# Copying the preceding tile's bank, and scoring the fourth batch of a block ahead of the messages

## The chip, the cores and the metric

The kernel runs on one core of one Trainium2 chip. The metric is the device time of one execution in microseconds, the median of the runs shown. A core has five engines with queues of their own: TensorE (PE in the rows, its weight loads PEld), VectorE (DVE), ScalarE (ACT), GpSimd (POOL) and SyncE (SP). They meet only at semaphores: an instruction waits until a count is reached, and adds to a count when it is done.

## What is computed

The reference is a chain of four parts over 6250 nodes and 100000 edges, sorted by their destination node: two layers of graph attention with a small network behind them, a dense mixture of experts, a second graph network, and a routed mixture of experts. The change touches the attention alone:

```
q = h @ Wq;  k = h @ Wk;  v = h @ Wv              # 8 heads of 32
e = sum(q[dst] * k[src], axis=-1) / sqrt(32)      # an edge's score for each head
m = segment_max(e, dst)
a = exp(e - m[dst]);  z = segment_sum(a, dst)
agg = segment_sum(v[src] * a / (z[dst] + 1e-9), dst)
out = agg @ Wo
```

## The kernel before

**Tiles, items, batches, blocks.** Nodes lie in 49 tiles of 128. Edges are cut into 832 *items* of 128 edges, each with one node tile. A *batch* is 4 items, a *block* 4 batches, a *round* 3 blocks. The kernel passes once over all 52 blocks of a layer, with a running maximum that is carried from block to block. The function `attention` (L937) writes one program for each engine, in which `rounds` (L920) runs `phase(i, k)` for every block: round 0 and the last rounds are written out, those between are one hardware loop whose body is three blocks. The order of each engine's work is the order of the statements in its `phase`.

**One batch.** GpSimd gathers the k and v rows of its edges from memory (L967). TensorE spreads two tables (`node_distance` L1087, `edge_distance` L1094), which ScalarE turns into 0/1 matrices (`node_hot` L1010, `edge_hot` L1016). `expand` (L1103, two halves of two items) multiplies one of them with the tile's q rows, so that each edge has its q in the first four PSUM banks. VectorE's `score` is a product with k (L1223) and a sum over each head (L1228). `message` (L1237) multiplies v by the weights. `add_up` (L1118) multiplies the other 0/1 matrix with the messages and adds the result into the PSUM bank of the item's node tile.

**One block.** When its four batches are scored, TensorE transposes the scores (`turn_scores` L1128), ScalarE takes them out of PSUM (`take_scores` L1033), and VectorE finds segment maxima (`local_max` L1254). Then `turn_ends` (L1132) on TensorE, `carry` on VectorE (L1264 to L1272), `carry_columns` (L1138) on TensorE, `merge` on VectorE (L1278 to L1283), `weigh` on ScalarE (L1038, L1039), `turn_weights` on TensorE (L1144 to L1148), `put_weights` on ScalarE (L1045, L1048), `rescale_sums` on VectorE (L1290), and then the block's messages can be made. Between these links VectorE scores the four batches of the *next* block, 4k+4 to 4k+7.

**The sums of the tiles.** Three PSUM banks hold the sums of three neighbouring node tiles. Edges are sorted, so a tile's items follow each other. After every item TensorE zeroes one column of the bank of the *next* tile (L1120), so that the first sum into it starts afresh. ScalarE's `keep` copies the item's bank to SBUF after every item (L1027), since it isn't known ahead which item is a tile's last. The bank and row of an item are read from a table into registers of each engine (`places_of` L906): rows of q, bank of the tile, bank of the next tile. Copies and sums go by half batches: `keep` waits until two items are summed, `add_up` of a half waits (`need(pe, copied, ...)`) until the copies of all earlier halves are done. In between, TensorE's `phase` puts half an `expand`.

**Order around the change.** In a block's `phase`, with q = 0 to 3, TensorE adds up batch g = 4k+q-2 and expands batch u = 4k+q+5. ScalarE does `node_hot`, `edge_hot`, then `keep(g)`, and stages indices for GpSimd's gathers at q = 1 and 3. VectorE ends its phase with messages 4k and 4k+1, `score` of 4k+7, messages 4k+2 and 4k+3; its next phase begins with a wait for `take_scores`.

## Time and profile before

| what | value |
|---|---|
| median of 3 runs (lowest, highest) | 6584.65 us (6556.1, 6599.15) |
| the profiled execution's own time | 6544.67 us |
| its span in the trace | 6542.9 us |
| PE, DVE, ACT, POOL busy | 70%, 61%, 31%, 43% of the span |
| the two attention layers, us from the span's start | about 347 to 1722 and 2001 to 3365 |

The median lies 40 us above the profiled execution. The span is from the first to the last instruction; the execution's time has 1.8 us more around it. The two attention layers take 2739 of the 6543 us. The chain that ended last is not of use here: it reaches back only into the last stage of the program. So the loop over blocks is read by its waits and by its timeline.

### The profile page before, as it was taken

How to read it: one execution, taken by the hardware profiler on the slowest of the kernel's cores; microseconds unless marked ns; L12 is line 12 of the kernel's file. 1: busy time of each engine (PE TensorE's matmuls, PEld its weight loads, DVE VectorE, ACT ScalarE, POOL GpSimd, SP SyncE). 2: the span in 40 equal slices, each digit the busy share in tenths (PEclk: the TensorE clock that was granted, in tenths of full speed). 3: DMA queues.
4: the chain of work that ended last, by engine and by line, in shares of the span. 5: the costliest groups of instructions: out<-in, count | busy, mean ns of one | idle time of the engine just before them, and what ended most of it. 6: DMA issues, size and time to landing. Idle time of an engine off the chain costs nothing. (4 is left out here: it accounts for less than half of the span.)

```text
span 6542.9 us, 104165 instructions
## 1 busy us (share of the span) xinstructions
PE 4595.6 (70%) x23436; PEld 3457.5 (53%) x23437; DVE 3985.9 (61%) x7269; ACT 1997.0 (31%) x4726; POOL 2832.8 (43%) x2898
## 2 busy tenths in 40 slices
PE   0678888888778888888876949655556555348990
PEld 0555555555565666666656949643334433315660
DVE  4667777777576777777656656796444445722332
ACT  0134444444323444444424323320000000313440
POOL 0066666666106666666600010004777776060116
PEclk9999999999889999999888979887777776559995
DMA  5465555555236666665530020002333333022113
GB/s 93 136 189 164 163 163 171 165 164 167 84 109 189 172 169 169 173 169 167 161 103 16 0 94 6 2 29 76 104 104 103 103 105 86 27 90 80 61 56 118
DMA packets 351851, 736.53 MB, mean 113 GB/s; under 512 B 74621, under 2 KB 192897, under 8 KB 351566
## 3 DMA queue, kind: packets, MB, share of 16 engines
q0 software_dynamic: 189824, 588.23, 31.5%
q1 hardware_dynamic: 161870, 146.69, 7.8%
q14 instruction: 118, 0.97, 0.1%
q8 instruction: 39, 0.64, 0.0%
HBM read 634.25 MB, written 100.43 MB: 112 GB/s over the span
## 5 line engine op out<-in xcount | busy, mean ns | idle before, releaser
L967 POOL DMA_INDIRECT rows_a<-kv_scratch,att_idx x848 | 854.6, 1008 | 1096.0 <-issue 563.9
L728 POOL DMA_INDIRECT rows_a<-k_scratch,sage_sum_idx x832 | 799.7, 961 | 855.9 <-issue 850.0
L1027 ACT ACTIVATE attention_rows_b<-ps x1664 | 649.3, 390 | 1366.2 <-PE ps L1120 1237.9
L967 POOL DMA_INDIRECT rows_c<-kv_scratch,att_idx x816 | 877.4, 1075 | 417.9 <-issue 247.1
L1103 PE MATMUL ps<-attention_rows_b,att_work 128*128 x3328 | 925.4, 408 | 72.4 <-issue 60.3
L1435 PE MATMUL ps<-rows_a 128*128 128x258 f32 x1664 | 614.9, 534 | 467.5 <-DMA rows_a<-k_scratch,sage_sum_idx 309.4
L1435 PEld LDWEIGHTS ps<-rows_a 128*128 128x128 f32 x1664 | 421.7, 265 | 660.5 <-DVE sage_rows_b L1413 417.2
L1118 PE MATMUL ps<-rows_a,att_work 128*128 128x264 f32 x1696 | 572.5, 455 | 211.0 <-ACT attention_rows_b L1027 165.0
L1103 PEld LDWEIGHTS ps<-attention_rows_b,att_work 128*128 128x128 f32 x3328 | 608.4, 201 | 184.7 <-issue 92.1
L1413 DVE TENSOR_TENSOR sage_rows_b<-sage_rows_b,ps 128x258 f32 x832 | 353.1, 424 | 566.0 <-PE ps L1435 370.5
L1118 PE MATMUL ps<-rows_c,att_work 128*128 128x264 f32 x1632 | 540.2, 448 | 147.8 <-ACT attention_rows_b L1027 119.1
L1228 DVE TENSOR_REDUCE att_work<-att_work 128x32 f32<-128x1024 f32 x416 | 508.2, 1222 | 14.3
L1118 PEld LDWEIGHTS ps<-rows_a,att_work 128*128 128x128 f32 x1696 | 273.0, 201 | 382.5 <-issue 327.1
L1118 PEld LDWEIGHTS ps<-rows_c,att_work 128*128 128x128 f32 x1632 | 257.6, 198 | 292.3 <-issue 241.0
L1223 DVE TENSOR_TENSOR att_work<-ps,rows_a 128x1024 f32<-128x1024 f32 x212 | 259.4, 1224 | 248.8 <-PE ps L1103 241.3
L712 ACT ACTIVATE sage_sum_idx<-src_idx 128x8 uint32 (+1 forms) x106 | 22.0, 208 | 1055.4 <-PE ps L1435 1040.4
L1223 DVE TENSOR_TENSOR att_work<-ps,rows_c 128x1024 f32<-128x1024 f32 x204 | 249.4, 1222 | 135.3 <-PE ps L1103 128.8
L1010 ACT ACTIVATE att_work<-ps,att_one_col 128x512 f32<-128x512 f32 x416 | 284.4, 684 | 115.7 <-PE ps L1087 71.8
L1619 ACT ACTIVATE ffn_raw<-ps,ffn_b 128x256 f32<-128x256 f32 x400 | 190.0, 475 | 370.0 <-PE ps L569 367.8
L1016 ACT ACTIVATE att_work<-ps,att_one_col 128x512 f32<-128x512 f32 x416 | 284.1, 683 | 5.8 <-PE ps L1094 5.8
L1120 PE MATMUL ps<-att_zeros 128*128 128x1 bf16 x1664 | 283.6, 170 | 0.0
L1237 DVE TENSOR_TENSOR rows_a<-rows_a 128x1024 f32<-128x1024 f32 x212 | 249.0, 1217 | 0.0
(395 smaller groups left out, 9304.4 us busy)
## 6 DMA issues: line engine op xcount, KB each, us to landing
kv_scratch<-rows_c SPq DMA_DIRECT2D x100, 256.0 KB
rows_a<-kv_scratch,att_idx POOLq DMA_INDIRECT x848, 3.7
slot_in<-rows_c SPq DMA_DIRECT2D x1, 13568.0 KB
rows_a<-slot_in SPq DMA_DIRECT2D x106, 128.0 KB
slot_out<-rows_a POOLq DMA_DIRECT2D x106, 128.0 KB
rows_a<-k_scratch,sage_sum_idx POOLq DMA_INDIRECT x832, 2.8
rows_c<-kv_scratch,att_idx POOLq DMA_INDIRECT x816, 3.7
h_scratch<-rows_a SPq DMA_DIRECT2D x2, 6400.0 KB
```

What stands on the lines that cost most here:

```text
L728: pool.indirect_dma_start(ring[:, slot, 0:D], None, table, bass.IndirectOffsetOnAxis(ap=idx[:, slot:slot + 1], axis=0)).then_inc(landed[sl ...
L967: pool.indirect_dma_start(r.halves[h][:, u, 0:KV], None, c.kv_dram[:, :], bass.IndirectOffsetOnAxis(ap=idx[:, slot:slot + 1], axis=0)).the ...
L1010: a.activation(r.st[n % 2].rearrange("p i n -> p (i n)"), c.ps[:, ST_PS:ST_PS + 512], ACT.Relu, bias=c.one_col[:, 0:1], scale=-1.0).then_i ...
L1016: a.activation(r.s[n % 2].rearrange("p i n -> p (i n)"), c.ps[:, S_PS:S_PS + 512], ACT.Relu, bias=c.one_col[:, 0:1], scale=-1.0).then_inc( ...
L1027: a.activation(c.rows_b[:, bass.ds(at[u], QW)], c.ps[:, bass.ds(in_bank(c, at[BATCH + u]), QW)], ACT.Copy).then_inc(copied, 1)
L1103: mm = pe.matmul(c.ps[:, u * D:(u + 1) * D], r.st[n % 2][:, u, :], c.rows_b[:, QW:][:, bass.ds(at[u], D)], start=True, stop=True)
L1118: pe.matmul(c.ps[:, bass.ds(in_bank(c, at[u]), QW)], r.s[n % 2][:, u, :], rows[:, u, D:SLOT], start=False, stop=True, skip_group_check=True)
L1120: mm = pe.matmul(c.ps[:, bass.ds(in_bank(c, at[BATCH + u]), 1)], c.zeros[:, :], c.zeros[:, 0:1], start=True, stop=True)
L1223: v.tensor_tensor(r.prod.rearrange("p (i n) -> p i n", i=BATCH), c.ps[:, 0:BATCH * D].rearrange("p (i n) -> p i n", i=BATCH), r.batch(n)[: ...
L1228: v.tensor_reduce(r.score[n // 4 % ROUND].rearrange("p (h i) -> p i h", h=H)[:, j:j + BATCH, :], r.prod.rearrange("p (i h k) -> p i h k", ...
L1413: v.tensor_tensor(to, to, ps, ALU.add).then_inc(added, 1)
L1435: mm = pe.matmul(c.ps[:, to:to + nw], s_buf[:, q, u, :], rhs, start=True, stop=True)
```

## The change

The bank that ScalarE copies at an item is no longer the item's own but that of the tile before it. The table gets a fourth kind, the bank of the preceding tile, and the sums of tile t-1 land at row offset t. So the copy of item j needs the sums of the items before j, and not of j. Waits go by item: `summed` counts items, the copy of item j waits for j sums, and the zeroing behind item j's sum waits for j copies. `add_up` takes its four items in one go, without an `expand` half in between, and in TensorE's `phase` the batches 4k and 4k+1 are both added up at the end of q = 3, behind `turn_scores` of the next block and the last `expand`. ScalarE takes the scores at q = 2, ahead of `keep(4k)`. VectorE scores batch 4k+7 ahead of all four messages. One copy of the last tile's bank is added at the end of a layer, and a third pass over the bank table when tables are made.

```diff
-                for k in range(2):
+                for k in range(3):
                     do(v.memset(bank_step[:, k, 2 - k::3], -1024.0))
                     do(v.tensor_tensor(moved, past, bc(bank_step[:, k].unsqueeze(1), [P, IC, NODE_TILES]), ALU.mult))
                     do(v.tensor_reduce(bank[:, k], moved, AX.X, ALU.add))
...
-                    for k in range(2):
+                    for k in range(3):
                         sp.dma_start(c.room_dram[k].rearrange("(c p) -> p c", p=P), bank_i[:, k]).then_inc(written, 16)
...
-                for k in range(2):
-                    do(v.tensor_copy(places[:, :, 1 + k], bank_rows[:, k, 0:ITEMS].rearrange("p (b u) -> p b u", u=BATCH)))
+                for k, to in enumerate((2, 3, 1)):
+                    do(v.tensor_copy(places[:, :, to], bank_rows[:, k, 0:ITEMS].rearrange("p (b u) -> p b u", u=BATCH)))
...
@@ ScalarE
                 def stage(g, n):
-                    need(a, summed, 4 * g - 20)
+                    need(a, summed, 8 * g - 40)
...
                 def edge_hot(b, n):
                     a.wait_ge(s_spread, b + 1)
-                    need(a, summed, 2 * b - 2)
+                    need(a, summed, 4 * b - 4)
...
-                def keep(b, between=None):
+                def keep(b):
                     at = places_of(a, c, b, 0, 2)
-                    for half in range(2):
-                        if half and between is not None:
-                            take_scores(between)
-                        a.wait_ge(summed, 2 * b + half + 1)
-                        for u in (2 * half, 2 * half + 1):
-                            need(a, copied, b * BATCH + u)
-                            a.activation(c.rows_b[:, bass.ds(at[u], QW)], c.ps[:, bass.ds(in_bank(c, at[BATCH + u]), QW)],
-                                         ACT.Copy).then_inc(copied, 1)
+                    for u in range(BATCH):
+                        need(a, summed, b * BATCH + u)
+                        need(a, copied, b * BATCH + u)
+                        a.activation(c.rows_b[:, bass.ds(at[u], QW)], c.ps[:, bass.ds(in_bank(c, at[BATCH + u]), QW)],
+                                     ACT.Copy).then_inc(copied, 1)
...
                             put_weights(blk, k)
+                        if q == 2 and within(i, ROUND, k + 1, 0, BLOCKS):
+                            take_scores(blk + 1)
                         if sums:
-                            keep(g, blk + 1 if q == 3 and within(i, ROUND, k + 1, 0, BLOCKS) else None)
+                            keep(g)
...
@@ TensorE
-                def add_up(i, n, at, half):
+                def add_up(i, n):
                     b = i * RB + n
-                    need(pe, copied, b * 4 + 2 * half)
-                    if half == 0:
-                        pe.wait_ge(s_ready, b + 1)
-                        pe.wait_ge(messages, b + 1)
-                        if n % 4 == 0:
-                            need(pe, rescaled, i * 2 * ROUND + n // 4 * 2)
+                    at = places_of(pe, c, b, 2, 2)
+                    pe.wait_ge(s_ready, b + 1)
+                    pe.wait_ge(messages, b + 1)
+                    if n % 4 == 0:
+                        need(pe, rescaled, i * 2 * ROUND + n // 4 * 2)
                     rows = r.batch(n)
-                    for u in (2 * half, 2 * half + 1):
+                    for u in range(BATCH):
                         pe.matmul(c.ps[:, bass.ds(in_bank(c, at[u]), QW)], r.s[n % 2][:, u, :], rows[:, u, D:SLOT],
-                                  start=False, stop=True, skip_group_check=True)
-                        mm = pe.matmul(c.ps[:, bass.ds(in_bank(c, at[BATCH + u]), 1)], c.zeros[:, :], c.zeros[:, 0:1],
-                                       start=True, stop=True)
-                    mm.then_inc(summed, 1)
+                                  start=False, stop=True, skip_group_check=True).then_inc(summed, 1)
+                        need(pe, copied, b * BATCH + u)
+                        pe.matmul(c.ps[:, bass.ds(in_bank(c, at[BATCH + u]), 1)], c.zeros[:, :], c.zeros[:, 0:1],
+                                  start=True, stop=True)
...
                     for q in range(4):
...
-                        if q != 3:
-                            spread(q)
+                        spread(q)
                         if q == 2:
                             turn_weights(blk)
-                        if sums:
-                            at_sum = places_of(pe, c, i * RB + g, 1, 2)
-                        if ahead:
-                            at_q = places_of(pe, c, i * RB + u, 0, 1)
-                        if q == 2 and ahead:
-                            expand(i, u, at_q, 0)
-                            expand(i, u, at_q, 1)
-                        if sums:
-                            add_up(i, g, at_sum, 0)
+                        if q < 2 and sums:
+                            add_up(i, g)
                         if q == 0:
                             turn_ends(blk)
                         if q == 1:
                             carry_columns(blk)
-                        if q == 2:
-                            spread(3)
+                        if ahead:
+                            at_q = places_of(pe, c, i * RB + u, 0, 1)
+                            expand(i, u, at_q, 0)
                         if q == 3 and within(i, ROUND, k + 1, 0, BLOCKS):
                             turn_scores(blk + 1, k + 1)
-                        if q != 2 and ahead:
-                            expand(i, u, at_q, 0)
-                        if sums:
-                            add_up(i, g, at_sum, 1)
-                        if q != 2 and ahead:
+                        if ahead:
                             expand(i, u, at_q, 1)
+                        if q == 3:
+                            add_up(i, g - 1)
+                            add_up(i, g)
...
@@ VectorE
                 def rescale_sums(blk):
                     v.wait_ge(r_ready, blk + 1)
-                    v.wait_ge(copied, blk * BLOCK)
+                    v.wait_ge(summed, blk * BLOCK)
...
                     if within(i, ROUND, k, 1, BLOCKS):
                         rescale_sums(blk)
+                    if ahead:
+                        score(i, 4 * k + 7)
                     message(i, 4 * k)
                     message(i, 4 * k + 1)
-                    if ahead:
-                        score(i, 4 * k + 7)
                     message(i, 4 * k + 2)
                     message(i, 4 * k + 3)
```

## Rows read from the trace of the kernel before

**Rows 1.** `local_max` of every block: line, times, duration ns min/median/max, first and last start

```profile
L1254 DVE TENSOR_TENSOR_SCAN att_work<-att_work x104: 424/425/437, 374.6 to 3311.2; 128x128 f32<-128x128 bf16 x104
```

**Rows 2.** Three blocks by stretch: length, busy PE, PEld, DVE, ACT, POOL, clock, DMA

```profile
837.81:866.51 28.70, 22.63 (x115) 15.97 (x115) 18.83 (x28) 12.06 (x32) 15.99 (x15) 0.94 0.50 142
866.51:891.32 24.81, 21.01 (x115) 14.92 (x115) 18.74 (x28) 12.13 (x32) 17.63 (x17) 1.00 0.64 184
891.32:915.99 24.67, 20.87 (x115) 14.93 (x115) 18.74 (x28) 12.13 (x32) 16.69 (x16) 1.00 0.63 176
```

**Rows 3.** Waits from 400 to 1600 us: us in total, times, longest

```profile
PE ps L1118 <- ACT attention_rows_b L1027: 141.5, 161, 2.8
...
DVE att_work L1254 <- ACT att_work L1033: 105.8, 46, 3.3
...
PE ps L1103 <- issue: 28.0, 46, 0.7
```

**Rows 4.** Timeline of TensorE in one block: start, us, engine line, idle before, releaser

```profile
898.40 0.38 PE L1087 MATMUL ps<-att_work,att_rank_of_node 128*128 128x512 bf16 x1
...
899.99 0.58 PE L1138 MATMUL ps<-att_one_col,rows_c 128*128 128x1 f32 x4
...
904.33 0.33 PE L1144 MATMUL ps<-ident,att_work 128*128 128x128 f32 x1 [0.26 <-ACT att_work L1039]
...
905.84 1.99 PE L1103 MATMUL ps<-attention_rows_b,att_work 128*128 x8 [0.61 <-issue]
908.33 0.71 PE L1118 MATMUL ps<-rows_c,att_work 128*128 128x264 f32 x2 [0.50 <-DVE rows_c L1237]
...
910.86 0.71 PE L1118 MATMUL ps<-rows_c,att_work 128*128 128x264 f32 x2 [0.81 <-ACT attention_rows_b L1027]
...
913.39 0.71 PE L1118 MATMUL ps<-rows_c,att_work 128*128 128x264 f32 x2 [1.26 <-ACT attention_rows_b L1027]
...
914.52 0.31 PE L1128 MATMUL ps<-ident,att_work 128*128 128x128 f32 x1
```

**Rows 5.** Timeline of ScalarE in the same block

```profile
898.90 0.69 ACT L1010 ACTIVATE att_work<-ps,att_one_col 128x512 f32<-128x512 f32 x1 [0.18 <-PE ps L1087]
...
903.78 0.30 ACT L1038 ACTIVATE att_work<-rows_a 128x128 f32<-128x128 f32 x1
...
912.35 0.91 ACT L1027 ACTIVATE attention_rows_b<-ps  x2 [1.61 <-PE ps L1120]
```

**Rows 6.** Timeline of VectorE in the same block

```profile
901.00 0.15 DVE L1278 COPY att_work<-ps 128x2 f32<-128x2 f32 x1
...
903.67 1.23 DVE L1223 TENSOR_TENSOR att_work<-ps,rows_a 128x1024 f32<-128x1024 f32 x1 [0.92 <-PE ps L1103]
...
906.36 0.43 DVE L1290 TENSOR_TENSOR ps<-ps,att_work 128x256 f32 x1 [0.21 <-issue]
...
909.04 1.22 DVE L1223 TENSOR_TENSOR att_work<-ps,rows_a 128x1024 f32<-128x1024 f32 x1
...
915.99 0.43 DVE L1254 TENSOR_TENSOR_SCAN att_work<-att_work 128x128 f32<-128x128 bf16 x1 [2.21 <-ACT att_work L1033]
```

**Rows 7.** Lines from 400 to 1600 us: busy us, mean ns, idle before

```profile
L1237 DVE TENSOR_TENSOR rows_a<-rows_a 128x1024 f32<-128x1024 f32 x92 | 108.1, 1217 | 0.0
```

**Rows 8.** Timeline of ScalarE and TensorE where a round of the loop begins

```profile
842.96 0.69 ACT L1010 ACTIVATE att_work<-ps,att_one_col 128x512 f32<-128x512 f32 x1 [2.44 <-issue]
...
844.11 0.91 ACT L1027 ACTIVATE attention_rows_b<-ps  x2
...
845.16 0.71 PE L1118 MATMUL ps<-rows_c,att_work 128*128 128x264 f32 x2 [1.89 <-ACT attention_rows_b L1027]
```

**Rows 9.** A stretch behind that wait, columns as in Rows 2

```profile
846.30:848.40 2.10, 2.10 (x7) 1.47 (x6) 0.00 (x0) 0.78 (x2) 1.75 (x2) 0.50 0.74 213
```

**Rows 10.** ScalarE's timeline at the end of the second layer

```profile
3357.46 0.91 ACT L1027 ACTIVATE attention_rows_b<-ps  x2 [2.61 <-PE ps L1120]
```

**Rows 11.** The table's DMAs: times, issue time ns min/median/max, first and last start

```profile
L265 SPq DMA_DIRECT2D room_scratch<-rows_a x2: 2814/3504/4195, 54.3 to 57.2; - x2
```

More of the change, by code:

```diff
@@ L98, in __init__ @@
         self.rank_dram = nc.dram_tensor("rank_scratch", [IC * P, RANKS, P], BF16, kind="Internal").ap()
-        self.room_dram = nc.dram_tensor("room_scratch", [2, IC * P], I32, kind="Internal").ap()
+        self.room_dram = nc.dram_tensor("room_scratch", [3, IC * P], I32, kind="Internal").ap()
         self.sid_dram = nc.dram_tensor("sid_scratch", [IC * P, P], F32, kind="Internal").ap()
@@ L115, in sb @@
             return ctx.enter_context(self.nc.sbuf_tensor(f"att_{what}", shape, dt))
-        self.places = sb("places", [1, BATCHES * 3 * BATCH], I32)
+        self.places = sb("places", [1, BATCHES * 4 * BATCH], I32)
         self.link_in = sb("link_in", [1, ITEMS], BF16)
@@ L228, in item_tables @@
     o += IC * P
-    bank_step = c.rows_a[:, o:o + 2 * NODE_TILES].rearrange("p (k j) -> p k j", k=2)
-    o += 2 * NODE_TILES
-    bank = c.rows_a[:, o:o + 2 * IC].rearrange("p (k c) -> p k c", k=2)
-    o += 2 * IC
-    bank_i = c.rows_a[:, o:o + 2 * IC].bitcast(I32).rearrange("p (k c) -> p k c", k=2)
-    o += 2 * IC
-    bank_rows = c.rows_a[0:1, o:o + 2 * IC * P].bitcast(I32).rearrange("p (k i) -> p k i", k=2)
-    assert o + 2 * IC * P <= NT * D
+    bank_step = c.rows_a[:, o:o + 3 * NODE_TILES].rearrange("p (k j) -> p k j", k=3)
+    o += 3 * NODE_TILES
+    bank = c.rows_a[:, o:o + 3 * IC].rearrange("p (k c) -> p k c", k=3)
+    o += 3 * IC
+    bank_i = c.rows_a[:, o:o + 3 * IC].bitcast(I32).rearrange("p (k c) -> p k c", k=3)
+    o += 3 * IC
+    bank_rows = c.rows_a[0:1, o:o + 3 * IC * P].bitcast(I32).rearrange("p (k i) -> p k i", k=3)
+    assert o + 3 * IC * P <= NT * D
     with Semaphores(nc) as s:
@@ L362, in _ @@
                 do(v.tensor_copy(row_f, c.item_tile[:, :]))
-                places = c.places[:, :].rearrange("p (b k u) -> p b k u", k=3, u=BATCH)
+                places = c.places[:, :].rearrange("p (b k u) -> p b k u", k=4, u=BATCH)
                 do(v.tensor_scalar(places[:, :, 0], row_f[:, 0:ITEMS].rearrange("p (b u) -> p b u", u=BATCH),
                                    float(QW), None, ALU.mult))
-                for k in range(2):
-                    do(v.tensor_copy(places[:, :, 1 + k], bank_rows[:, k, 0:ITEMS].rearrange("p (b u) -> p b u", u=BATCH)))
+                for k, to in enumerate((2, 3, 1)):
+                    do(v.tensor_copy(places[:, :, to], bank_rows[:, k, 0:ITEMS].rearrange("p (b u) -> p b u", u=BATCH)))
                 each = row_f.rearrange("p (b u) -> p u b", u=BATCH)
@@ L906, in places_of @@
 def places_of(eng, c, b, first, kinds):
-    at = c.places[0:1, bass.ds(b * 3 * BATCH + first * BATCH, kinds * BATCH)]
+    at = c.places[0:1, bass.ds(b * 4 * BATCH + first * BATCH, kinds * BATCH)]
     return c.nc.values_load_multi_w_load_instructions(
@@ L1078, in _ @@
                 keep(BATCHES - 1)
-                a.wait_ge(copied, ITEMS)
+                a.wait_ge(summed, ITEMS)
+                last = 5 * 512 + NODE_TILES % 3 * 512
+                a.activation(c.rows_b[:, NT * QW:(NT + 1) * QW], c.ps[:, last:last + QW], ACT.Copy).then_inc(copied, 1)
+                a.wait_ge(copied, ITEMS + 1)
             @block.tensor
@@ L1208, in _ @@
                 for n in (end - 2, end - 1):
-                    at_sum = places_of(pe, c, ROUNDS * RB + n, 1, 2)
-                    add_up(ROUNDS, n, at_sum, 0)
-                    add_up(ROUNDS, n, at_sum, 1)
+                    add_up(ROUNDS, n)
             @block.vector
@@ L1286, in rescale_sums @@
                     v.wait_ge(r_ready, blk + 1)
-                    v.wait_ge(copied, blk * BLOCK)
-                    at = in_bank(c, places_of(v, c, blk * 4, 1, 1)[0])
+                    v.wait_ge(summed, blk * BLOCK)
+                    at = in_bank(c, places_of(v, c, blk * 4, 2, 1)[0])
                     sums = c.ps[:, bass.ds(at, D)].rearrange("p (h k) -> p h k", h=H)
@@ L1526, in _ @@
                     v.memset(c.rows_c[:, FULL_ROWS // P * D:NT * D], 0.0).then_inc(zeroed, 1)
-                z = c.rows_b[:, 0:NT * SUMW].rearrange("p (t n) -> p t n", n=SUMW)[:, :, D:SUMW]
+                z = c.rows_b[:, SUMW:(NT + 1) * SUMW].rearrange("p (t n) -> p t n", n=SUMW)[:, :, D:SUMW]
                 inv3 = inv.rearrange("p (t h) -> p t h", h=H)
@@ L1535, in norm @@
                 def norm(g, parity):
-                    sums = c.rows_b[:, bass.ds(g * 2 * SUMW, 2 * SUMW)].rearrange("p (t n) -> p t n", t=2)
+                    sums = c.rows_b[:, SUMW:][:, bass.ds(g * 2 * SUMW, 2 * SUMW)].rearrange("p (t n) -> p t n", t=2)
                     v.wait_ge(turned, g + 1)
```

2 lines of the change are left out of this document (1 added, 1 removed).

## The prediction

> **What bounds the kernel now.** I read the slices of the page first: two long stretches with all engines at work are the attention layers. `local_max` runs once per block, 104 times in two layers [rows 1], so its starts cut the layers into blocks. Inside the loop two blocks of a round take 24.67 and 24.81 us and the first of each round 28.70 [rows 2]; about 30 of the 104 are of the long kind, one per pass of the loop. In a plain block TensorE is busy 20.9 of 24.7 us and VectorE 18.7 [rows 2], so neither is full: the block is a cycle of waits. The table of waits names them, over 46 blocks: TensorE waits 141.5 us for copies of ScalarE, 3.1 per block, and VectorE 105.8 us, 2.3 per block, for the scores to come out of PSUM [rows 3]. The timeline shows where. Late in the block TensorE stands before half a sum for 0.50, 0.81 and 1.26 us, and only then transposes the next block's scores, at 914.52 [rows 4], although the fourth score began at 909.04 and so, by the 2.48 us of a score, was done at 911.5 [rows 6]. VectorE, through with its messages, waits 2.21 us for this [rows 6]. The change aims at both: the copy no longer follows its own sum, and the fourth score and the transposition come ahead.
>
> **The block after, walked through.** I add up TensorE's path from one transposition of the scores to the next, since its order is fixed and all others hang on it. Prices: two items of a sum 1.13 us (913.39 to 914.52, so 0.565 each), an `expand` 2.0, the transposition 0.3 [rows 4]; a score 2.48 (903.67 to 906.15, the start of the rescaling less its 0.21 idle), `merge` 1.75 (901.00 to 902.75) [rows 6].
> - *Transposition and half an expand:* 0.3 + 1.0 = 1.3.
> - *Batches 4k and 4k+1, eight items:* 4.5 bare. Their first message must be there; VectorE starts it at the transposition and takes 1.22 [rows 7], so it is in time. The scores are taken ahead of `keep(4k)`, and the copies queued behind that wait are not needed before the sums begin. In the first batch ScalarE can copy one item behind TensorE. In the second the order of ScalarE costs: its fourth copy of the first batch can start about 2.0 after the sums began (three items and a hand-over), then come a copy's 0.4 (two take 0.91 [rows 5]), `node_hot` and `edge_hot` with 1.15 (842.96 to 844.11 [rows 8]), the first copy of the second batch 0.4 and a hand-over of 0.13 (copies end at 913.26 [rows 5], the sum starts at 913.39 [rows 4]): the second zeroing goes at 4.1 in place of 3.4. So 5.2 with **0.7 of waiting**. Time: 6.5.
> - *q = 0, spread and four items:* ScalarE starts `node_hot` 0.50 after the spread (898.40 [rows 4], 898.90 [rows 5]), needs 1.15 for its two matrices, 0.4 for the first copy, 0.13 for the hand-over. So the second zeroing goes 2.2 after the spread's start, and two items (1.13) and a restart (0.1) follow: 3.4, against 2.7 bare. **0.7 of waiting** that the half `expand` in between used to fill. What is queued behind it is `turn_ends`, and VectorE's `carry` waits for that. Time: 9.9.
> - *`turn_ends` and expand:* 0.3, register loads 0.3 (below), 2.0. Time: 12.5. The same **0.7** in q = 1, 3.4 again. Time: 15.9.
> - *To the weights:* `carry_columns` 0.58 [rows 4], `merge` 1.75, a hand-over 0.18 and ScalarE's 0.55 (903.78 [rows 5] to 904.33 [rows 4]): 19.0. TensorE's expand and spread fit beside it. `turn_weights` 0.9 (904.33 to 905.84 less 0.61), loads 0.3, expand 2.0: 22.2.
> - *Score 4k+7:* 2.48 and 0.13: **24.8**. TensorE has a spread and half an `expand` to do meanwhile, and waits for the rest, 1.2.
>
> Where the stall goes: VectorE does its messages (4.9), the maxima (0.9) and a score after the last score, and at 8.3 comes to `carry`, whose `turn_ends` is there only at 10.2. Its 2.2 us move from the head of the phase to `carry`. TensorE's waits for copies (3.1) become three of 0.7 and one for the score. So 24.8 against 24.74, the mean of the two plain blocks: +0.06 x 104 = **+6 us**.
>
> **Register loads.** Each `add_up` now reads its places itself. Ahead of an expand in q = 0 and q = 1, and after `turn_weights`, a load stands right behind an instruction that waits. Before, the same place after `turn_weights`, with two loads, shows 0.61 us that no wait explains, in each of the 46 blocks [rows 3, 4]; the two loads ahead of other sums show nothing. So one load at such a place costs 0 to 0.61; I take 0.3, half of it for half the loads. Three of them counted at either end move the sum by 0.9 a block, 94 us. The Trainium skill ("Perfetto Trace Analysis", "Sequencer Loop") says that engine instructions wait in a queue while the sequencer reads on, and that control instructions are carried out by it. By that alone loads cost nothing and the block would take about 24.0; the 0.61 shows that here they do not always hide.
>
> **The head of a round.** There ScalarE starts 2.44 us late with no wait to name, and TensorE waits 1.89 for its copy [rows 8]; then the clock is granted at 0.50, which is 1.2 GHz, for some 2 us [rows 9]. The block is 4.0 longer, of which about 2.5 is the delay and 1.45 the clock. After the change the same 2.5 lies before the second zeroing of q = 0, on top of 0.7: TensorE then stands 3.2 in one piece. The delay costs the same; the clock may cost 0 to 1.4 more. I take 0.4 x 30 = **+12 us**, the lower part, since the waits around it are fewer.
>
> **The rest.** At the end of a layer nothing but sums and copies is left, and TensorE and ScalarE take turns, 3.5 us per half batch with 2.61 of idling [rows 10]; copies behind sums save about 1 us on four halves: **-8 us** in two layers. The tables get a third pass of VectorE and a third DMA of 3.5 us to issue [rows 11], once: **+4 us**. The last copy, twice 0.4, is nothing. The gathers are staged in the same quarters, and SyncE's tables wait for the same steps; both have most of a block to spare.
>
> Sum: +6 + 12 - 8 + 4 = +14 on the profiled execution's 6544.67, so 6559. The median shown lies 40 above that; moved by the same 14, it gives **6600 us**.
>
> **Rivals.** *Copies leave the path altogether* (faster): if ScalarE has its first copies done before TensorE needs them, the three waits of 0.7 go and nothing takes their place: -2.1 x 104 = -218, 6380 us. For it: a copy needs only earlier sums now. Against it: the order of ScalarE's queue, where two matrices that hang on the spread stand before every `keep`. Half of it would be 6490. *Loads in the open* (slower): as each zeroing stops TensorE's sequencer until the copy is counted, it has no lead, and every load behind a sum shows. Its place is the three above; it decides for slower from about 0.5 us each, +0.6 a block; at 0.61 each +97, 6697 us. For it: the 0.61. Against: it came with two loads. *The clock falls inside plain blocks* (slower): waits of 0.7, 0.7 and 1.2 make TensorE pay the 1.45 of the round's head in every block: +151, 6750 us. Against it: the clock stays at 1.00 through waits of 0.50, 0.81 and 1.26 in a row [rows 2, 4]. The Trainium skill ("TensorE: Matmul & The Clock Gate", "What's actually happening") has the clock fall to half after idling, as the round's head shows. *The early score brings nothing by itself:* if score 4k+7 were held up by its `expand`, the transposition would be no earlier; that is in the forecast, where the score waits from 21.4 to 22.2.
>
> **Numbers.** A measurement here tells a change of about 1% (65 us) from none. Forecast within 1%: 0.45. Faster by more: 0.24 (0.14 for the copies wholly or mostly off the path, 0.10 for free loads and shorter waits than I took). Slower by more: 0.31 (0.24 loads in the open and longer hand-overs, 0.07 the clock). The range takes in both ends of the loads (94) and the clock at the round's head: 6505 to 6730; it leaves out most of the first rival and the last.
>
> **What would show it.** Right: VectorE idles before `carry` for `turn_ends` and no longer for `take_scores`; TensorE idles three times a block some 0.5 to 0.7 before a zeroing, released by ScalarE's copy; plain blocks of 24.3 to 25.3. Wrong: no idling before zeroings (first rival); "issue" before expands above 0.5 (second); a granted clock under 1.00 in plain blocks (third); or a block whose end is not set by the score of its fourth batch.

## The result, and the profile after

The kernel after took **6502.06 us** (median of 4 runs, 6496.76 to 6505.75), beside 6591.9 us for the kernel before in the same job (4 runs, 6556.1 to 6609.92). The ratio is 0.987, 95% interval 0.9826 to 0.9913: faster by 1.3%, where 6600 and "within 1%" were forecast. The profiled executions stand at 6503.86 and 6544.67 us, only 41 apart; nearly all of the other 49 of the medians' 90 lies between the profiled execution of before and its median. Ratios leave out runs more than 1.5% above the fastest of their kernel; four runs of the kernel before in the experiments are of that kind, and count in its median and range only. So there are two questions: what changed between the two traces, and why the kernel before spreads over 54 us and the one after over 9.

The first is answered by landmarks: the first and last `local_max` of each layer, and the first instruction of ScalarE in the stage behind it.

| stretch | before, us | after, us | difference |
|---|---|---|---|
| start to the first block | 374.6 | 376.5 | +1.9 |
| blocks of layer 1 (51 intervals) | 1321.9 | 1334.9 | +13.0 |
| end of layer 1 | 57.1 | 37.8 | -19.3 |
| between the layers | 260.9 | 260.0 | -0.9 |
| blocks of layer 2 | 1296.9 | 1284.8 | -12.1 |
| end of layer 2 | 57.5 | 37.0 | -20.5 |
| the rest | 3174.2 | 3171.2 | -3.0 |

The loops are even (+1), and all the gain of this pair lies in the two ends. First the blocks after. In this grouping by line `local_max` waits 1.7 us in total, over 104 blocks, for the scores ([rows 3] had 105.8 us over 46 of them). Columns: busy us, mean ns | idle before, with what ended it:

```profile
L1245 DVE TENSOR_TENSOR_SCAN att_work<-att_work 128x128 f32<-128x128 bf16 x104 | 43.4, 417 | 1.7 <-ACT att_work L1030 1.7
```

Blocks of after, the round of [rows 2] and one block of layer 2. Columns as there:

```profile
842.26:871.38 29.12, 23.10 (x112) 16.22 (x114) 18.74 (x30) 12.27 (x33) 16.55 (x16) 0.94 0.50 144
871.38:896.44 25.06, 21.36 (x112) 15.25 (x114) 18.66 (x29) 12.20 (x33) 17.38 (x17) 1.00 0.61 178
...
2436.77:2461.87 25.10, 21.54 (x112) 15.18 (x114) 18.67 (x30) 12.21 (x33) 16.49 (x16) 1.00 0.61 172
```

A plain block is 25.1 us at a clock of 1.00, longer than the 24.67 and 24.81 of [rows 2]. The waits of after, 400 to 1600 us, as in [rows 3]:

```profile
DVE att_work L1257 <- PE ps L1134: 188.0, 45, 7.2
...
PE ps L1122 <- ACT attention_rows_b L1024: 51.2, 61, 2.0
```

VectorE's wait has moved from `take_scores` to `carry` (L1257, 4.2 a block). TensorE's wait for copies fell from 3.1 to 1.1 a block (51.2 over 46 blocks). In the plain block of layer 2, TensorE and then VectorE, as in [rows 4, 6]:

```profile
2436.97 0.71 PE L1119 MATMUL ps<-rows_a,att_work 128*128 128x264 f32 x2 [0.58 <-DVE rows_c L1228]
...
2440.22 0.71 PE L1119 MATMUL ps<-rows_c,att_work 128*128 128x264 f32 x2 [0.35 <-issue]
...
2442.71 0.32 PE L1133 MATMUL ps<-ident,att_work 128*128 128x128 f32 x1
...
2443.51 1.99 PE L1105 MATMUL ps<-attention_rows_b,att_work 128*128 x8 [0.36 <-issue]
...
2447.50 0.17 PE L1122 MATMUL ps<-att_zeros 128*128 128x1 bf16 x1 [0.51 <-ACT attention_rows_b L1024]
...
2448.77 0.58 PE L1139 MATMUL ps<-att_one_col,rows_c 128*128 128x1 f32 x4
...
2451.74 0.33 PE L1145 MATMUL ps<-ident,att_work 128*128 128x128 f32 x1
...
2456.40 1.13 PE L1105 MATMUL ps<-attention_rows_b,att_work 128*128 x4 [1.07 <-DVE att_work L1214]
...
2457.66 0.30 PE L1129 MATMUL ps<-ident,att_work 128*128 128x128 f32 x1
```

```profile
2443.25 0.28 DVE L1257 COPY att_work<-ps 1x128 f32<-1x128 f32 x1 [3.17 <-PE ps L1134]
...
2454.93 1.23 DVE L1214 TENSOR_TENSOR att_work<-ps,rows_a 128x1024 f32<-128x1024 f32 x1 [0.58 <-PE ps L1105]
```

Counted from the transposition before (2457.66 less one block, 2432.56), `turn_ends` starts at 10.2, `carry_columns` at 16.2, `turn_weights` at 19.2, the last score at 22.4, the next transposition at 25.1. The forecast's walk had 9.9, 15.9, 19.0, 22.2 and 24.8.

The 0.58 in the first row, before the sums of batch 4k+1, is put down to the last of VectorE's four messages, but these sums wait for the second, which ended at 2434.58. What lies in the wait is a register load of TensorE (L909, `places_of`): 0.59 us from 2436.12 on, behind the last zeroing of batch 4k.

Then the ends, from the last `local_max` to the next stage, columns as in [rows 2]: before, then after.

```profile
1696.42:1753.51 57.09, 36.69 (x117) 23.44 (x118) 13.44 (x24) 13.84 (x37) 0.00 (x0) 0.50 0.05 15
3311.24:3368.73 57.49, 36.68 (x117) 23.43 (x118) 13.77 (x25) 13.84 (x36) 0.00 (x0) 0.50 0.06 18
```

```profile
1711.41:1749.22 37.81, 26.42 (x128) 18.41 (x127) 13.43 (x25) 16.66 (x41) 0.00 (x0) 0.77 0.08 23
3294.01:3330.96 36.95, 24.46 (x128) 16.82 (x127) 13.77 (x26) 16.65 (x41) 0.00 (x0) 0.87 0.09 28
```

Before, the whole end runs at a granted clock of 0.50, and TensorE is idle a third of it; after, it is 20 us shorter, at 0.77 and 0.87.

For the second question the trace of before has rows that I had not read. This stretch of six blocks late in layer 2 has blocks of 27.3 us:

```profile
3099.73:3263.20 163.47, 142.56 (x686) 101.62 (x685) 112.42 (x169) 72.65 (x192) 100.12 (x96) 0.88 0.56 158
```

The granted clock is 0.88 there, and 1.00 in the plain blocks of [rows 2].

### The profile page after: what moved, and what is told of

It reads as the page before. It is cut to its first block and busy times, and to the rows that moved or that the text cites. A ratio compares the mean times of both kernels' runs of the same rounds, so it can differ in the third digit from the quotient of the medians.

```text
span 6502.2 us, 104791 instructions
## 1 busy us (share of the span) xinstructions
PE 4581.4 (70%) x23234; PEld 3445.8 (53%) x23437; DVE 3979.9 (61%) x7274; ACT 2009.1 (31%) x4728; POOL 2834.4 (44%) x2898
## 5 line engine op out<-in xcount | busy, mean ns | idle before, releaser
L1105 PE MATMUL ps<-attention_rows_b,att_work 128*128 x3328 | 881.7, 404 | 182.4 <-DVE att_work L1214 147.1
L1119 PE MATMUL ps<-rows_a,att_work 128*128 128x264 f32 x1696 | 521.8, 434 | 68.7 <-DVE rows_a L1228 22.0
L1119 PE MATMUL ps<-rows_c,att_work 128*128 128x264 f32 x1632 | 520.5, 441 | 51.3 <-issue 29.7
L1119 PEld LDWEIGHTS ps<-rows_a,att_work 128*128 128x128 f32 x1696 | 257.0, 191 | 175.3 <-issue 124.1
L1122 PEld LDWEIGHTS ps<-att_zeros 128*128 128x128 bf16 x1664 | 162.6, 98 | 292.2 <-issue 249.7
```

The source lines that it names most:

```text
L1105: mm = pe.matmul(c.ps[:, u * D:(u + 1) * D], r.st[n % 2][:, u, :], c.rows_b[:, QW:][:, bass.ds(at[u], D)], start=True, stop=True)
L1119: pe.matmul(c.ps[:, bass.ds(in_bank(c, at[u]), QW)], r.s[n % 2][:, u, :], rows[:, u, D:SLOT], start=False, stop=True, skip_group_check=Tru ...
L1122: pe.matmul(c.ps[:, bass.ds(in_bank(c, at[BATCH + u]), 1)], c.zeros[:, :], c.zeros[:, 0:1], start=True, stop=True)
```

## The experiments

Each kernel ran beside the kernel before, whose medians in the three jobs were 6574.85, 6584.25 and 6601.42 us, between 6524.88 and 6626.35.

**Does before lose its clock inside its blocks?** *block_filled* is the kernel before, with TensorE kept at work in its two longest waits, ahead of the second half sum of batch 4k (12 small matmuls) and of the first of 4k+1 (18):

```diff
+                def fill(blk, n):
+                    pe.wait_ge(r_ready, blk + 1)
+                    for _ in range(n):
+                        pe.matmul(c.ps[:, X_PS + 400:X_PS + 512], c.zeros[:, :], c.zeros[:, 0:112], start=True, stop=True)
...
                            expand(i, u, at_q, 1)
+                        if q == 3:
+                            fill(blk, 18)
                         if sums:
                             add_up(i, g, at_sum, 0)
...
+                        if q == 2:
+                            fill(blk, 12)
                         if sums:
                             add_up(i, g, at_sum, 1)
```

> The kernel before, with 12 and 18 small matmuls of zeros (128x112, bf16, into unused columns of PSUM) put into TensorE's two long waits at the end of each block; they take less time than the waits. Theory 1 (the executions of the kernel before lie 0 to 65 us above the profiled one because TensorE's clock falls in a varying number of plain blocks, as in the eight blocks of 27.3 us at a clock of 0.88 near the end of its second layer): no plain block under a clock of 0.98, 24.7 us each, the median at 6530 to 6550 and the runs within 20 us of each other. Rival (the spread has another cause, or filling costs time): the median at 6580 or more, the spread 40 us or more as before.

Measured: 6487.02 us (6 runs, 6484.03 to 6490.27), ratio 0.9887 (0.9846 to 0.9929): more work, less time than forecast, and a spread of 6 us. One of its blocks, columns as in [rows 2]:

```profile
2422.31:2446.98 24.67, 22.22 (x143) 16.39 (x145) 18.74 (x29) 12.15 (x32) 16.68 (x16) 1.00 0.61 175
```

Layer 2 repeats 25.3, 24.8, 24.7 to its end, and the loops take 1313.4 and 1265.9 us: 39.4 less than in the profiled execution of before. Its ends are 13.5 us shorter in all, since fills stand in the last block too. *block_unfilled* keeps the two waits and has no matmul in them (`fill(blk, 0)`).

> block_filled with no filling matmul: only its two waits on a count reached long before stand in TensorE's program. Theory (the matmuls hold the clock up): the time and the spread of the kernel before, 6530 to 6620. Rival (the waits alone shift the order into a better one): 6480 to 6500, as block_filled.

Measured: 6548.35 us (10 runs, 6533.68 to 6625.26), ratio 0.9985 (0.9935 to 1.0034): the time and the spread of before; its loops take 37 us more than block_filled's. So it is the matmuls, not the shifted order. *before_again* is the kernel before once more.

> The kernel before, unchanged, once more with a trace. Theory (its TensorE clock falls inside some plain blocks, and in how many differs from one execution to the next): blocks of 24.67 at a granted clock of 1.00 stand beside blocks of 25.3 to 27.4 at 0.87 to 0.95, in another place or number than in the first trace; and the sum of what its blocks lie above 24.7, 24.8 and the round's head explains its distance from 6487, the time of the kernel before with its waits filled, up to some 10 us. Rival: the spread lies elsewhere (gathers, the stages between the layers), and the blocks are as in the first trace.

Measured: 6616.53 us (one execution). Its loops take 1335.9 and 1361.9 us, 118.5 more than block_filled's; 6487 + 119 = 6606, 11 below the measured time, and its ends, which block_filled also fills, are 13.5 longer. Against the first trace of the same kernel it is 72 us slower, and its loops are 79 longer: the difference between the two executions lies in the blocks. Layer 2 has 27.3 us blocks nearly throughout, from its eleventh on. One of them, and its stretches of 1 us around the fall of the clock:

```profile
2435.24:2462.65 27.41, 23.82 (x115) 16.96 (x114) 18.73 (x28) 12.13 (x32) 16.67 (x16) 0.87 0.54 158
...
2457.24:2458.24 1.00, 0.48 (x3) 0.16 (x2) 1.00 (x2) 0.30 (x1) 1.00 (x1) 1.00 0.77 180
2458.24:2459.24 1.00, 0.26 (x1) 0.26 (x2) 1.00 (x1) 0.87 (x3) 0.79 (x1) 0.67 0.43 160
2459.24:2460.24 1.00, 1.00 (x4) 0.60 (x5) 0.10 (x1) 0.77 (x2) 0.91 (x1) 0.50 0.49 102
```

TensorE's timeline at this place, and at the same place in a block of the first trace of before (24.67 us, clock 1.00):

```profile
2453.92 0.71 PE L1118 MATMUL ps<-rows_a,att_work 128*128 128x264 f32 x2 [0.52 <-DVE rows_a L1237]
...
2456.45 0.71 PE L1118 MATMUL ps<-rows_a,att_work 128*128 128x264 f32 x2 [0.81 <-ACT attention_rows_b L1027]
...
2458.99 1.24 PE L1118 MATMUL ps<-rows_a,att_work 128*128 128x264 f32 x2 [1.26 <-ACT attention_rows_b L1027]
...
2461.18 0.46 PE L1128 MATMUL ps<-ident,att_work 128*128 128x128 f32 x1
```

```profile
2307.01 0.71 PE L1118 MATMUL ps<-rows_c,att_work 128*128 128x264 f32 x2 [0.51 <-DVE rows_c L1237]
...
2309.55 0.71 PE L1118 MATMUL ps<-rows_c,att_work 128*128 128x264 f32 x2 [0.81 <-ACT attention_rows_b L1027]
...
2312.08 0.71 PE L1118 MATMUL ps<-rows_c,att_work 128*128 128x264 f32 x2 [1.26 <-ACT attention_rows_b L1027]
...
2313.21 0.31 PE L1128 MATMUL ps<-ident,att_work 128*128 128x128 f32 x1
```

The waits are the same to 0.01 us: 0.5, 0.81, 1.26, in sight of each other. In the one block the clock stands through them. In the other it falls to 0.50 within the third wait, and from the third sum to the transposition it is 2.19 us in place of 1.13. The waits put the clock at risk; whether it falls differs from block to block and from execution to execution.

**Are the ends the hand-over or the clock?** *tail_serial* is the kernel after, where in the last six batches the sum of an item waits for that item's copy:

```diff
                     for u in range(BATCH):
+                        if isinstance(b, int) and b >= BATCHES - 6:
+                            need(pe, copied, b * BATCH + u + 1)
                         pe.matmul(c.ps[:, bass.ds(in_bank(c, at[u]), QW)], r.s[n % 2][:, u, :], rows[:, u, D:SLOT],
```

> The changed kernel, but in the last block's six batches of sums every item waits for its own copy, so that TensorE and ScalarE take turns again as at the end of a layer before. Theory 1 (the gain of the profiled pair sits in the end of each layer, 57 us before and 37 after from the last local_max to the next stage): the end grows back to 55 us or more in both layers, 35 to 60 us in all, so 6535 to 6560; plain blocks stay at 25.1 us. Rival (the end of the layer is beside the point, the loop of blocks holds the gain): 6500 as the changed kernel, within 10.

Measured: 6565.31 us (12 runs, 6558.39 to 6574.78), ratio 0.9996 (0.9966 to 1.0027). Its loops are those of after (1334.7 and 1283.1); the ends took 66.3 and 66.1, and 58 of the 63 us above after come from there. The turns go by item here and by half batch in before, so these ends are longer than before's. *tail_filled* is the kernel before with fills in its last block and last two batches alone.

> The kernel before with small matmuls into an unused corner of PSUM in TensorE's waits of the last block and of the last two batches alone; the loop is as before. Read from the trace, from the last local_max of a layer to the first instruction of the next stage, 57.1 and 57.5 us before and 37.8 and 37.0 after. Theory: about half of these 20 us is the clock at 1.2 GHz and half the copy that follows its own sum, so 46 to 51 us here. Rival 1: only the hand-overs count, 55 to 58 us. Rival 2: only the clock counts, 37 to 42 us. The whole time says little, since the loop keeps its own spread.

Measured: 6618.65 us (one execution), with loops of 1339.1 and 1368.0 (many blocks of 27.3). The ends took 50.4 and 50.8, as the theory had it. Windows of the ends, tail_serial and then tail_filled:

```profile
1714.74:1781.07 66.33, 38.26 (x126) 22.49 (x124) 13.44 (x25) 16.26 (x41) 0.00 (x0) 0.55 0.04 13
```

```profile
1712.61:1763.04 50.43, 35.97 (x243) 26.63 (x244) 13.43 (x24) 13.87 (x37) 0.00 (x0) 0.70 0.06 17
```

A clock of 0.70 in place of 0.50 gives 6.7 us an end; the fills did not hold it up wholly. The other 13 are the copy that no longer follows its own sum and the rest of the clock, which comes with it: how these two share them isn't settled.

**What does each part of the change do to a block?** *score_back* is the kernel after with VectorE's old order, two messages ahead of the fourth score:

```diff
-                    if ahead:
-                        score(i, 4 * k + 7)
                     message(i, 4 * k)
                     message(i, 4 * k + 1)
+                    if ahead:
+                        score(i, 4 * k + 7)
```

> The changed kernel with VectorE's order put back: messages 4k and 4k+1, then score 4k+7, then the other two messages. Theory 1 (the score of the fourth batch ends the cycle of a block): its 2.3 us of messages come onto the path, less 0.8 that the score waits for its expand now: plain blocks of 26.3 to 26.8 us against 25.1, 125 to 170 us in all, so 6625 to 6670. Rival (TensorE's order alone sets the block): 6500, within 15.

*score_only* is the kernel before with the reverse of this edit, VectorE's new order and nothing else.

> The kernel before with nothing but VectorE's new order: batch 4k+7 scored ahead of the four messages. Theory: the sums of 4k and 4k+1, ahead of the transposition on TensorE, wait for messages that come 2.48 us later, so a plain block of 26 to 27.2 in place of 24.7: 6700 to 6850, TensorE's clock below 1.00 in part of them. Rival: the fourth score was the last to arrive, and its being early takes VectorE's wait of 2.2 away: blocks of 23 to 24, 6400 to 6500.

*bank_only* has the copies of the preceding bank with their waits by item, and everything else in the order of before; the bank and the finer waits were not tried apart. Against the kernel after:

```diff
-                def add_up(i, n):
+                def add_up(i, n, at, half):
...
-                    for u in range(BATCH):
+                    for u in (2 * half, 2 * half + 1):
                         pe.matmul(c.ps[:, bass.ds(in_bank(c, at[u]), QW)], r.s[n % 2][:, u, :], rows[:, u, D:SLOT],
                                   start=False, stop=True, skip_group_check=True).then_inc(summed, 1)
                         need(pe, copied, b * BATCH + u)
...
(TensorE's phase, take_scores within keep(4k+1), and VectorE's phase: as before)
```

> The copies of the preceding tile's bank and the waits by item, with the order of all three engines as in the kernel before (half an expand between two halves of a sum, take_scores between the second and third copy, two messages ahead of the fourth score). Theory: the copies were TensorE's waits, 3.1 us in a block; with them off the path and the old order's fillers kept, a plain block falls from 24.7 to 22.5 to 23.9, the clock stays at 1.00 in layer 2, and the ends of the layers are as short as in the kernel after (37 to 38 us): 6300 to 6430. Rival: the block is held by the fourth score and VectorE's chain, so that only the clock and the ends are gained: blocks of 24.6 to 25.0, 6440 to 6490. If the preceding bank itself costs something in the loop (more waits by item), blocks are 25 or longer and the time 6500 or more.

*bank_early* is bank_only with VectorE's new order.

> As bank_only, with VectorE scoring batch 4k+7 ahead of the four messages. TensorE adds up 4k and 4k+1 before it transposes the scores, so the messages of both stand ahead of the transposition, and they come one score (2.48 us) later. Theory: the early score fits only TensorE's new order; here TensorE waits for message 4k and the block is 1.5 to 2.5 longer than in bank_only: +160 to +260. Rival: the early score helps by itself: 1 to 2 us shorter than bank_only, -100 to -200.

| bank copied | TensorE and ScalarE | fourth score | blocks inside layer 2, us | median, us (runs) | ratio, 95% |
|---|---|---|---|---|---|
| own | old order | after two messages (before) | 24.7 to 27.4 | 6574.85 to 6601.42 | 1 |
| own | old | ahead (score_only) | 29.9 to 32.0 | 7123.64 (4) | 1.0839, 1.0771 to 1.0907 |
| preceding | old | after two (bank_only) | 23.4 to 23.5 | 6292.7 (4) | 0.9577, 0.9517 to 0.9637 |
| preceding | old | ahead (bank_early) | 27.8 to 28.9 | 6795.23 (4) | 1.0342, 1.0278 to 1.0407 |
| preceding | new | after two (score_back) | 26.7 to 27.9 | 6729.35 (4) | 1.0261, 1.0205 to 1.0318 |
| preceding | new | ahead (after) | 25.1 to 25.7 | 6502.06 (4) | 0.987, 0.9826 to 0.9913 |

The change's gain comes with the bank, and its new order spends most of it. The bank alone, with the old order, is 209 us faster than the change: 198 in the loops (1230.0 + 1191.6 against 1334.9 + 1284.8) and 11 in the ends (32.1 and 31.9). Neither half of the new order works without the other: all three mixed kernels are slower than before, and slower than forecast. Where the old order of TensorE meets the early score, the table of waits has TensorE before the sums of 4k, waiting for a message (score_only, 2500 to 2900 us, 13 blocks; `take_scores` for VectorE follows from it):

```profile
PE ps L1118 <- DVE rows_a L1237: 36.1, 9, 4.0
...
DVE att_work L1254 <- ACT att_work L1033: 85.6, 13, 7.6
```

4.0 us a wait for the messages (36.1 over 9), and 6.6 for the scores. With TensorE's new order and the old one of VectorE (score_back, same stretch) the half `expand` ahead of the transposition waits for the fourth score's product, 2.7 at longest, and `carry` for `turn_ends`, 6.1 a block:

```profile
PE ps L1105 <- DVE att_work L1214: 43.9, 29, 2.7
...
DVE att_work L1257 <- PE ps L1134: 90.8, 15, 6.6
```

These waits are not all of it: the granted clock over the loop of layer 2 is 0.86 in score_only, 0.92 in bank_early and 0.95 in score_back, and 1.00 in bank_only and after. How waits and clock share the loss wasn't measured.

In bank_only TensorE's wait for the messages is 0.92, and `local_max` has none. A plain block there, as in [rows 2], and TensorE's waits around its start:

```profile
2410.28:2433.71 23.43, 20.45 (x115) 15.04 (x115) 18.67 (x29) 12.26 (x33) 16.21 (x16) 1.00 0.65 184
```

```profile
2404.91 0.71 PE L1119 MATMUL ps<-rows_a,att_work 128*128 128x264 f32 x2 [0.92 <-DVE rows_a L1238]
...
2408.41 0.71 PE L1119 MATMUL ps<-rows_a,att_work 128*128 128x264 f32 x2 [0.71 <-issue]
...
2414.90 0.17 PE L1122 MATMUL ps<-att_zeros 128*128 128x1 bf16 x1 [0.51 <-ACT attention_rows_b L1026]
```

The 0.81 and 1.26 before the half sums are gone ([rows 4]): the sums from 2404.91 to 2408.99 have no wait for a copy; ScalarE copies an item while TensorE sums the next. The last row, a zeroing that waits 0.51, comes a second time at 2420.36.

**Do the small waits count?** *keep_first* is the kernel after with ScalarE's first copy of a batch ahead of `node_hot` and `edge_hot`, at q = 0, 1 and 3.

> The changed kernel, but at q = 0, 1 and 3 ScalarE makes the first copy of a batch ahead of its two 0/1 matrices, not behind them. Theory 1 (the zeroing of the second item waits 0.5 to 0.7 for a copy that stands behind these matrices): the waits before zeroings go, plain blocks of 23.8 to 24.4 us against 25.1, 70 to 130 us in all, so 6370 to 6430. Rival (the place of that wait is taken at once by register loads or by the matrices, which now come 0.5 later): plain blocks above 24.8, 6470 or more.

Measured: 6501.8 us (9 runs, 6494.15 to 6506.57), ratio 0.9905 (0.9873 to 0.9936), as after. VectorE's waits from 2100 to 3050 us, after and then keep_first:

```profile
DVE att_work L1257 <- PE ps L1134: 127.2, 38, 3.8
DVE att_work L1269 <- PE ps L1139: 51.1, 37, 1.4
```

```profile
DVE att_work L1262 <- PE ps L1139: 148.3, 38, 4.1
...
DVE att_work L1274 <- PE ps L1144: 29.7, 37, 0.9
```

What `carry_columns` (second row) gains, `turn_ends` (first row) loses: 178.3 and 178.0 together. The block stayed at 25.1. *bank_loads* is bank_only with TensorE's places for q = 3 read at q = 2, ahead of the sums of 4k:

```diff
+                        if q == 2:
+                            more = within(i, RB, u + 1, 0, BATCHES)
+                            later = (places_of(pe, c, i * RB + g + 1, 2, 2),
+                                     places_of(pe, c, i * RB + u + 1, 0, 1) if more else None)
                         if sums:
                             add_up(i, g, at_sum, 0)
```

> bank_only with TensorE's places for q = 3 read at q = 2, ahead of the sums of batch 4k; in bank_only TensorE stands 0.71 us behind the zeroing before them, put down to issue, in a plain block. Theory (loads behind a waiting instruction show): the 0.71 goes, and as the transposition of the scores comes right behind, the block is 0.3 to 0.7 shorter: 6220 to 6265. Rival (VectorE's messages or the fourth score end last there): within 10 us of 6293.

Measured: 6296.46 us (4 runs, 6293.39 to 6300.08), no gain. The 0.71 of issue is gone; in its place stands the zeroing of the same half sum (bank_loads, one block):

```profile
2412.69 0.17 PE L1122 MATMUL ps<-att_zeros 128*128 128x1 bf16 x1 [0.42 <-ACT attention_rows_b L1026]
```

*bank_both* adds keep_first's edit to bank_loads, at q = 0 and 1.

> bank_loads, and ScalarE's first copy ahead of node_hot and edge_hot at q = 0 and 1, where TensorE stands 0.51 us twice a plain block before a zeroing in bank_only. Theory: unlike in the kernel after, TensorE is the fuller engine here (it is 88% busy), so each wait that goes shortens the block: 0.4 to 1.0 less than bank_loads, 6120 to 6220. Rival, as keep_first showed in the kernel after: the wait turns up elsewhere, within 15 us of bank_loads.

Measured: **6159.57 us** (4 runs, 6158.49 to 6163.11), ratio 0.9372 (0.9293 to 0.9451), the fastest kernel here. Its plain blocks are 21.9 us. The first of a round in layer 2 takes 22.2:

```profile
2422.28:2444.47 22.19, 20.24 (x115) 15.12 (x115) 18.65 (x29) 12.24 (x33) 17.31 (x16) 1.00 0.69 194
```

Nearly the same edit brings nothing in the kernel after and 137 us here: 1.5 a block, for which twice 0.51 was to be had in plain sight. Rows of bank_loads account for most of that, a sum and the zeroing behind it, first with the wait and then without:

```profile
2417.16 0.69 PE L1119 MATMUL ps<-rows_a,att_work 128*128 128x264 f32 x2
2418.36 0.17 PE L1122 MATMUL ps<-att_zeros 128*128 128x1 bf16 x1 [0.51 <-ACT attention_rows_b L1026]
...
2420.14 0.69 PE L1119 MATMUL ps<-rows_a,att_work 128*128 128x264 f32 x2
2420.67 0.17 PE L1122 MATMUL ps<-att_zeros 128*128 128x1 bf16 x1
```

Between the starts lie 1.20 and 0.53. The row counts idling from the end of the sum's 0.69, but without a wait the next instruction starts before that end; so a row of 0.51 costs 0.67, and two of them 1.34. In bank_both both are gone. The busy share of TensorE would not have told the two orders apart: 85.8% of a block in after (21.54 of 25.10), 87.3% in bank_only (20.45 of 23.43).

## Why the prediction was wrong

**The block after, walked through: the length right, two of its parts not.** 24.8 forecast, 25.1 measured, each landmark 0.2 to 0.3 late. VectorE waits at `carry` for `turn_ends`, as it said (3.2 us in the block shown; the walk has 8.3 to 10.2, so 1.9). "A block whose end is set by the score of its fourth batch" holds too: the walk's 1.2 of waiting for it is there as 1.07, one step earlier, at the half `expand` ahead of the transposition. But of three waits of 0.7 before zeroings one is left, 0.51 in q = 1. In the second batch of sums and in q = 0 a register load stands in their place, 0.58 and 0.35, and TensorE comes so late by it that ScalarE's copy is nearly there. That the landmarks fit is in part luck.

**Register loads: right in size, not in place.** Of the three places that were named only the `expand` of q = 0 shows one, 0.36; the other two loads, 0.35 and 0.58, stand before sums, where the forecast had none. That makes 1.29 a block for 0.9; 0.3 was taken for each, 0.61 the upper end. bank_loads shows that such a wait can cover another, so its row is not its price.

**The head of a round: mis-sized.** ScalarE's stall and TensorE's 1.91 for it are there after as before (2.44 and 1.89 in [rows 8]), and not the 3.2 in one piece that the forecast had:

```profile
847.89 0.69 ACT L1010 ACTIVATE att_work<-ps,att_one_col 128x512 f32<-128x512 f32 x1 [2.70 <-issue]
```

```profile
849.57 0.17 PE L1122 MATMUL ps<-att_zeros 128*128 128x1 bf16 x1 [1.91 <-ACT attention_rows_b L1024]
```

The stall comes in layer 1 alone, 14 times and not 30: "one per pass of the loop" was read from one round. Over these 14 a head is 4.25 longer than a plain block after (29.35 on average) and 4.05 before (28.79), which makes 3 us in all and not 12. The loss of clock that was priced does occur, in four of them: 30.2 to 30.5 us at a granted clock of 0.89, beside ten of 28.7 to 29.3 at 0.94.

**The rest: the first failed step.** The ends were put at -8 us, from one row of idling [rows 10] and 1 us on four halves. They were -40. The stretch in which sums and copies take turns is longer than four halves, and its granted clock is 0.50 all along; I priced a hand-over and left the clock out. The table's third pass and DMA, +4, measured +1.9.

**The clock rival: the step that failed, with the other sign.** "The clock stays at 1.00 through waits of 0.50, 0.81 and 1.26 in a row" was true of the two blocks in [rows 2] and taken for all. With the two longer of these waits filled the loops are 39 us shorter than in the profiled execution of before, and 119 shorter than in before_again. I asked whether the change would *add* falls; in layer 2 it took them away: over the loop TensorE's granted clock goes from 0.96 to 1.00 there (0.975 and 0.973 in layer 1), and it is 1.00 all the way from 2100 to 3050 us after, where its waits are shorter and further apart. That this is the reason in the kernel after was not isolated; in the kernel before it was, by the fills. So the 24.74 that the walk was set against was the block at its best. Against block_filled's loops those of the change are 40 us longer (2619.7 less 2579.3), where the forecast had 18 for blocks and heads; it is the clock that pays for it.

The Trainium skill ("TensorE: Matmul & The Clock Gate", "What's actually happening") has the clock as throttled unless activity holds it up, and says that the same kernel runs a different number of matmuls cold at its start from one run to the next. The fills agree with the first (6487 us with them, 6548 without), and the two traces of before show the second in the middle of a loop: equal waits, a granted 1.00 in one block and 0.50 in the other.

**Moved by the same 14.** The median of before lay 40 us above its profiled execution, and I carried these 40 over to the kernel after. By the two traces of before such a distance is the clock in the blocks, and the kernel after, whose four runs lie within 9 us, doesn't pay it. This step alone accounts for 40 of the 98 us between 6600 and 6502; the ends are 32, and the loops, +1 in the profiled pair for +18, another 17. The small rest is tables, -2, and the stages behind the layers and between them, -4.

**Copies leave the path altogether:** given 0.14 with 6380 and, for half of it, 6490. The measured time lies by the second, by another way. The copies did leave the path, but the rival took the block with the copies gone and the order otherwise free. bank_only and bank_both come near to what it would have been: 6293 and 6160, with 0.51 twice and 0.43 once a plain block still spent on copies.

**The early score brings nothing by itself:** right, and by another way. The hold-up by its `expand` is there and small (0.58 in the block shown, 0.8 forecast). Alone the early score costs 500 us (6795.23 against 6292.7, and 7123.64 against 6584.25), since the messages come later for TensorE's old order, and the clock falls. With TensorE's new order it is needed: 227 us (6729.35 against 6502.06).

## What to carry to other kernels

A change of several parts is worth pricing part by part: here the new buffer alone gave 4.2%, and the new order built around it gave 2.9 points of that back. Before setting a walk against "the block before", list the lengths of *all* blocks with their granted clock, in both layers; a spread of a per cent between executions is itself a cost, and a change that ends it gains against the median what no single trace shows. A wait's row is not its price: 0.71 covered another wait, and rows of 0.51 gave nothing in one order and 0.67 each in another. Nor is its releaser always the cause: 0.58 put down to a message was a register load. And landmarks that fit do not show that the parts between them do.

## What the runs showed of the hardware

- TensorE's clock can be held up by work without use: 30 matmuls of 112 columns a block made the kernel before faster, 6487.02 for 6574.85 us, and brought its spread from 101 us to 6.
- A loss of clock can repeat itself block after block: in layer 2 of before_again blocks of 27.3 us follow each other from the eleventh nearly to the end, 1038 us at a mean of 0.87. In the first trace most losses last one block; what decides between the two isn't shown.

```profile
2271.46:3309.16 1037.70, 903.14 (x4334) 643.95 (x4333) 711.78 (x1065) 460.74 (x1216) 635.97 (x609) 0.87 0.55 158
```

- ScalarE's stall with no wait to name, at the head of a round (2.4 to 3.3 us before, 2.4 to 2.7 after), appears 14 times in layer 1 and never in layer 2, in both kernels, though both layers run the same phases. The Trainium skill ("Runtime: NRT & Kernel Launch", "Instruction fetch mechanics") says that a taken branch to code out of reach waits for a fetch; no run here shows whether that is it, nor why one layer is spared.
